# The one-hots of a graph network's segment sums built on ScalarE in place of VectorE

**Trace summary.** One profiled execution on the slowest core, in us unless ns is written; L12 is line 12 of the kernel. 1 busy time (PEld: TensorE's weight loads), 2 busy tenths in 40 slices (PEclk: granted clock), 3 DMA queues, 4 the chain that ended last, 5 costly groups with the idle time before them and its releaser, 6 DMA issues.

```text
span 2387.9 us, 34045 instructions
## 1 busy us (share of the span) xinstructions
PE 1709.8 (72%) x10691; PEld 1424.4 (60%) x10691; DVE 1266.8 (53%) x2063; ACT 538.9 (23%) x666; POOL 1750.2 (73%) x1706
## 2 busy tenths in 40 slices
PE   4788887878888788878766666666666667576664
PEld 3666666767676667666655555555555656555553
DVE  6665665555655565555533334455455445445544
ACT  3223311211221222122141212222221222222122
POOL 4777777777777777777647777777777777777773
PEclk7899998898888898889868778778787787878877
DMA  7232222222222222222222222222222222222221
GB/s 187 80 87 80 83 71 75 69 65 75 72 64 74 72 63 73 75 61 72 58 66 60 58 56 60 55 63 63 56 62 59 58 61 59 60 57 63 62 57 38
DMA packets 157682, 162.98 MB, mean 68 GB/s; under 512 B 62602, under 2 KB 128068, under 8 KB 157500
## 3 DMA queue, kind: packets, MB, share of 16 engines
q0 software_dynamic: 53632, 109.29, 17.5%
q1 hardware_dynamic: 75303, 38.99, 6.0%
q10 hardware_dynamic: 28693, 14.02, 2.1%
HBM read 143.29 MB, written 18.80 MB: 68 GB/s over the span
## 4 chain that ended last, share of the span: by engine, by line
POOL 63%; issue 30%; DMA 4%; PE 2%; DVE 1%; POOLq 1%; ACT 1%; ACTq 0%; SPq 0%; DVEq 0%
POOL gx L710 33%; POOL gx L640 30%; DMA gx<-x_table,ids 1%; DMA ids<-in_ids 1%; DMA base_i_d<-x1T 1%; POOLq L89 0%; DMA x_table<-mid 0%; DMA dst_table<-mid 0%; PE ps L1156 0%; PE ps L1012 0%; PE ps L1133 0%; PE ps L1302 0%; PE ps L1261 0%; DMA w_up<-in_w_up 0%; DMA gx<-src_table,ids 0%
## 5 line engine op out<-in xcount | busy, mean ns | idle before, releaser
L640 POOL DMA_INDIRECT gx<-x_table,ids x832 | 866.8, 1042 | 293.1 <-issue 263.6
L710 POOL DMA_INDIRECT gx<-src_table,ids x832 | 849.2, 1021 | 274.9 <-issue 266.0
L1133 PE MATMUL ps<-onehot,mid 128*128 128x128 f32 x3328 | 398.6, 279 | 6.9 <-DVE mid L1503 6.1
L1133 PEld LDWEIGHTS ps<-onehot,mid 128*128 128x128 f32 x3328 | 391.8, 196 | 13.2 <-DVE mid L1503 6.3
L1221 PE MATMUL ps<-rel_in,ones_bf 1*128 1x512 bf16 x208 | 81.7, 482 | 395.9 <-DMA rel_in<-rel_d 330.6
L1684 DVE TENSOR_TENSOR mid<-ps,gx 128x1024 f32<-128x1024 f32 x104 | 127.4, 1225 | 444.4 <-DMA gx<-src_table,ids 443.0
L1234 PEld LDWEIGHTS ps<-bwin,onehot_t 128*128 128x128 f32 x1664 | 315.0, 291 | 62.5 <-issue 62.3
L1234 PE MATMUL ps<-bwin,onehot_t 128*128 128x128 f32 x1664 | 341.9, 389 | 0.0
L1487 DVE TENSOR_TENSOR prod<-gx,rhat 128x768 f32<-128x768 f32 x104 | 100.1, 963 | 423.5 <-DMA gx<-x_table,ids 423.5
L1056 PEld LDWEIGHTS ps<-w,hid 128*128 128x128 f32 x1664 | 274.3, 251 | 26.8 <-ACT hid L838 22.4
L1056 PE MATMUL ps<-w,hid 128*128 128x128 f32 x1664 | 278.5, 338 | 10.5 <-ACT hid L838 10.3
(11 more groups left out here) (205 smaller groups left out, 1581.4 us busy)
## 6 DMA issues: line engine op xcount, KB each, us to landing
gx<-x_table,ids POOLq DMA_INDIRECT x832
gx<-src_table,ids POOLq DMA_INDIRECT x832, 2.5
emb_in<-emb_d SPq DMA_DIRECT2D x208, 48.0 KB
bwin<-dst_table SPq DMA_DIRECT2D x104, 62.5 KB
emb_d<-onehot_t SPq DMA_DIRECT2D x39, 128.0 KB, 2.7
mid<-in_x_t SPq DMA_DIRECT2D x13, 256.0 KB, 5.8
x_table<-mid ACTq DMA_DIRECT2D x13, 256.0 KB, 5.6
ids<-in_ids SPq DMA_DIRECT2D x208, 8.0 KB
```

Source lines behind the costliest of these rows:

```text
L640: pool.indirect_dma_start(out=gx[s][:, t, :], out_offset=None, in_=x_table, in_offset=bass.IndirectOffsetOnAxis(ap=ids[s][:, t:t + 1], axi ...
L710: pool.indirect_dma_start(out=gx[s][:, t, :], out_offset=None, in_=src_table, in_offset=bass.IndirectOffsetOnAxis(ap=ids[s][:, t:t + 1], a ...
L1133: mm = pe.matmul(ps[:, 6 + s, c * W:c * W + W], mid[s][:, t, c * F:c * F + F], onehot[s][:, t, :], start=(t == 0), stop=(t == TPG - 1))
```

**Starting point.**

| | before |
|---|---|
| time, median of 3 | 2388.15 us |
| profiled execution, span | 2387.9 us |
| GpSimd busy | 1750.2 us (73%) |
| TensorE busy | 1709.8 us (72%) |
| VectorE busy | 1266.8 us (53%) |
| ScalarE busy | 538.9 us (23%) |
| gathers of layer 1 (L640), 832: mean | 1.042 us |
| gathers of layer 2 (L710), 832: mean | 1.021 us |
| one-hots on VectorE (L1443), 208: mean | 1.218 us |
| Relu of 1024 columns on ScalarE (L941), 104: mean | 1.057 us |
| chain that ended last | GpSimd 63%, issue 30% |

**Task.**

```
# layer 1, per edge e
h = silu(emb(length) @ w0 + b0); h = silu(h @ w1 + b1); w = h @ w2 + b2
m[e] = products of w, the gathered xs[src], xv[src] and the direction
agg = segment sum of m by dst;  x1 = layernorm(x + agg @ w_out)
# layer 2, per edge e
m[e] = relu(src_table[src] + dst_table[dst] + attr @ we)
agg = segment mean of m by dst; node update, residual, layer norms
```

**Change tried.** ScalarE builds the one-hot of each group by eight activations, one per tile of 128 columns, that write the absolute value of `rel - column`, and one activation on the 1024 columns that writes relu(1 - that value). In layer 1 it does so at the end of its step for the group, behind the two Silus and the side task; TensorE's segment matmuls get a wait for it. In layer 2 it does so at the start of its step, and a second Relu writes the bf16 copy, which was a cast of the f32 one-hot before. VectorE's comparison goes in both layers. The branch for general inputs keeps VectorE's own one-hots.

```diff
+            def onehot_gaps(n, s):
+                for t in range(TPG):
+                    gap = act.activation(onehot[s][:, t, :], iota_n[:], ACT.Abs,
+                                         bias=rel[:, bass.ds(n * TPG + t, 1)], scale=-1.0)
+                gap.then_inc(onehot_gap, 1)
...
-            def mlp(n, s, r, beside=None):
+            def mlp(n, s, r, beside=None, general_path=False):
...
                 if beside:
                     side(*beside)
+                if live(n, NG) and not general_path:
+                    if live(n - 2, NG):
+                        act.wait_ge(seg_done, n - 1)
+                    if isinstance(n, int) and n == 0:
+                        act.wait_ge(dprep, 11)
+                    onehot_gaps(n, s)
+                    act.wait_ge(onehot_gap, n + 1)
+                    act.activation(onehot[s][:], onehot[s][:], ACT.Relu, bias=1.0,
+                                   scale=-1.0).then_inc(onehot1_built, 1)
...
             def relu(n, s, r, beside=None, general_path=False):
                 if live(n, NG):
-                    act.wait_ge(onehot_built, n + 1)
                     if live(n - 2, NG):
                         act.wait_ge(seg2_done, n - 1)
-                    act.copy(onehot_b[s][:], onehot[s][:])
+                    if not general_path:
+                        onehot_gaps(n, s)
+                        act.wait_ge(onehot_gap, NG + n + 1)
+                        act.activation(onehot_b[s][:], onehot[s][:], ACT.Relu, bias=1.0,
+                                       scale=-1.0)
+                        act.activation(onehot[s][:], onehot[s][:], ACT.Relu, bias=1.0,
+                                       scale=-1.0)
                     act.wait_ge(sums_ready, n + 1)
                     act.activation(hrelu[s][:], sums[s], ACT.Relu).then_inc(relu_done, 1)
...
# TensorE, layer 1, ahead of the segment matmuls of group n-2
+                        pe.wait_ge(onehot1_built, n - 1)
...
# VectorE
-            def build_onehot(n, s):
-                return dve.tensor_tensor(onehot[s][:], along(iota_n[:], 1, TPG),
-                                         along(rel[:, bass.ds(n * TPG, TPG)], 2, W), ALU.is_equal)
...
-                if not general:
-                    build_onehot(n, s)
...
-                        if live(n - 3, NG):
-                            dve.wait_ge(seg2_done, n - 2)
-                        build_onehot(n - 1, o).then_inc(onehot_built, 1)
```

More of the change, by code:

```diff
@@ L355, in gnn_kernel @@
         range_step = sem("range_step")
+        onehot_gap, onehot1_built = sem("onehot_gap"), sem("onehot1_built")
         side2_cnt, side2_means, side2_zstep, side2_stored = (
@@ L363, in gnn_kernel @@
             pair("ids2_loaded"), pair("rel_loaded"), pair("pre_loaded"), pair("gathered2"))
-        rel_spread, onehot_built = sem("rel_spread"), sem("onehot_built")
+        rel_spread = sem("rel_spread")
         gathered_b = pair("gathered_b")
@@ L895, in _ @@
             with act.If(general == 1):
-                run_steps(act, NG, 1, HEAD, mlp)
+                run_steps(act, NG, 1, HEAD, lambda n, s, r: mlp(n, s, r, None, True))
                 node_phase(0)
@@ L932, in side2, with relu @@
                         side2_stored, 16)
-            def relu(n, s, r, beside=None):
+            def relu(n, s, r, beside=None, general_path=False):
                 if live(n, NG):
-                    act.wait_ge(onehot_built, n + 1)
                     if live(n - 2, NG):
                         act.wait_ge(seg2_done, n - 1)
-                    act.copy(onehot_b[s][:], onehot[s][:])
+                    if not general_path:
[5 more added lines that the diff above has]
+                                       scale=-1.0)
                     act.wait_ge(sums_ready, n + 1)
@@ L983, in _ @@
             with act.If(general == 1):
-                run_steps(act, NG, 0, 2, relu)
+                run_steps(act, NG, 0, 2, lambda n, s, r: relu(n, s, r, None, True))
                 last_phase(0)
```

**Effect.** Run time went up by 4.6%.

The changed kernel took 2499.02 us (median of 4 runs, 2497.05 to 2503.86), the kernel before 2389.19 us beside it: a ratio of 1.0461 (95% interval 1.0444 to 1.0479). The forecast was 2343 us.

A forecast was written before the change was run, and what follows sets the result against it. GpSimd's gathers bounded the kernel before; afterwards layer 1 was expected at about 11.0 us a group through TensorE and ScalarE. 2388 - 60 (layer 2 gain) + 15 (layer 1 loss) gave near 2343 us, range 2280 to 2425.

The forecast's parts named there:

- GpSimd sets the pace: Both layers before: eight gathers per group bound the time; VectorE's SBUF-only operations hold them, 0.6 us a group in layer 2.
- The hold goes in layer 1 too: Layer 1 gathers: no longer held by VectorE's one-hot, GpSimd alone would gain perhaps 0.3 to 0.5 us of 10.87 a group.
- The build takes 3.2 to 4.9 us: ScalarE's one-hot per group: eight Abs on 128 columns at 0.27 to 0.48 us apiece, plus a Relu like 1.06 us.
- A new ring: Layer 1, per group: segment matmuls 3.84, one-hot build, Silu 0.69, third MLP product 2.05 us; about 11.0 us expected.
- The strongest way to the other side: Layer 1: Abs at 0.48 us and a microsecond more side work make 12.6 us a group, lose 180 us; about 2505 us.

**Why the prediction was wrong.**

The change closes a ring once per group of layer 1: the segment matmuls (messages by one-hot) free the one-hot buffer, ScalarE builds the next one-hot there and only then runs the Silu behind it in its queue, that Silu feeds TensorE's third MLP product, and the next segment matmuls stand behind that product. The forecast saw this ring and counted it too short.

The main cause: TensorE stands nearly idle while ScalarE works, its granted clock falls to the lower level in that wait or at its end, so that the matmuls behind the wait, which belong to the ring, take 3.28 + 4.12 us instead of the 2.05 + 3.84 us of the forecast. Layer 1 went from 10.88 to 12.42 us a group. Two kernels show the two halves. With the same one-hots on ScalarE but one step later in its queue, so that the ring is open, the time was 2311.37 us (2499.02 with the ring). With the ring left whole, but TensorE kept at its upper clock by doing the first MLP product seven times, it was 2336.15 us, near the forecast of 2343. So of the 183 us by which layer 1 differs between the closed ring and the open one (1291.5 and 1108.1 us from first to last gather), 153 went with the clock.

Point by point:

- **GpSimd sets the pace, and its gathers are held by VectorE's one-hot, whose operands all lie in SBUF, the core's on-chip memory: right.** In layer 2 the forecast was a gain of about 60 us. With layer 2 alone changed the time went from 2390.62 to 2338.18 us; between first and last gather of layer 2 the changed kernel needs 54.6 us less, and its mean gather is 0.955 instead of 1.021 us, which is 55 us over 832 gathers. The Trainium skill ("SBUF — State Buffer", section "SBUF: two separate sides") says that VectorE and GpSimd share a port pair that one of them holds for a whole instruction, VectorE with two SBUF inputs only against a GpSimd operation that reads SBUF. The trace agrees with such a hold: before, a gather that started during the one-hot took 1.58 us, 0.63 too long, and once the one-hot had gone from VectorE the mean gather was 0.955 us, the undisturbed length; the ports themselves no run shows.
- **The hold goes in layer 1 too, worth 0.3 to 0.5 us a group: right in kind, somewhat too large.** With the ring open layer 1 took 1108.1 us, 24 less than before, or 0.23 us a group. The mean gather went only from 1.042 to 1.008 us, for other VectorE operations on SBUF alone still catch gathers: one that started within such an operation took 1.37 us.
- **The build takes 3.2 to 4.9 us: right.** Eight Abs ran in 2.45 us and the Relu in 1.06, together 3.5.
- **A new ring: right, but mis-sized, and this is the step that failed.** The forecast summed 9.8 to 11.5 us, expected about 11.0, and so a loss of some 15 us in layer 1; the ring took 12.42 us and the loss was 159.5. The terms that were off are the matmuls. The third product was taken from one row at 2.05 us, a row at the full clock, though the page before has a mean of 2.68 us a group (278.5 us over 104 groups, line below); in the ring it took 3.28. The segment matmuls took 4.12 instead of 3.84. Together that is 1.51 us a group, slightly more than the whole miss of 1.42 (12.42 against 11.0). With TensorE kept busy the ring was 10.94 us (1138.1 / 104), close to the forecast of 11.0: its other terms held.
- **What was left out.** The sum let TensorE wait a few microseconds per group without a price. Before the change TensorE's granted clock was 0.89 in the mean over layer 1, after it 0.83; with TensorE kept busy, 0.98. In the group looked at, the clock was 1.00 (2.4 GHz) in one group's segment matmuls, 0.78 in the mean over the wait, in which TensorE had 1.84 us of work in 5.7, and 0.50 (1.2 GHz) in the third product behind it. The Trainium skill ("TensorE: Matmul & The Clock Gate", section "HAM oscillation — how this bites in real kernels") describes such a loop, where each wait lets the clock fall and the next burst starts slow. The trace agrees, with those 0.78 and 0.50.
- **The strongest way to the other side** was named with 2505 us (its own terms, 2388 + 180 - 60, give 2508). That lies close to the 2499 measured, but by luck: it blamed a dear Abs (0.48 us) and a microsecond of side work. An Abs cost 0.31 us (2.45 / 8); the matmuls at the lower clock took the time that it gave to the Abs.

How much is the clock's further fall and how much the choice of row? The segment matmuls and the third product in the kernel before:

```profile
L1133 PE MATMUL ps<-onehot,mid 128*128 128x128 f32 x3328 | 398.6, 279 | 6.9 <-DVE mid L1503 6.1
...
L1056 PE MATMUL ps<-w,hid 128*128 128x128 f32 x1664 | 278.5, 338 | 10.5 <-ACT hid L838 10.3
```

Against their means (398.6 / 104 = 3.83 and 2.68 us) the two bursts grew by 0.89 us a group, 92 us over layer 1. The rest of the 1.51 us a group, some 65 us, lies in having taken a row at the full clock for the mean, which had groups at the lower clock in it already.

**What to carry to other kernels.**

When work moves to a near idle engine, follow its queue: what stands behind it there and who waits for that. A build that waits for TensorE and holds back what TensorE needs next closes a ring; here putting it one step later in the same queue opened the ring with the same work on ScalarE (2311 against 2499 us). In a ring with TensorE the matmul terms belong at the clock that TensorE has after the wait which the change brings, not at that of the fastest row; take the mean of the page and the row at the lower clock as bounds (here 2.68 and 3.78 us for the third product, which took 3.28).

**What the runs showed of the hardware that was not expected.**

- More matmuls made the kernel faster: seven first products in place of one took the time from 2499 to 2336 us, as the granted clock of layer 1 rose from 0.83 to 0.98. Sixteen records of the third product took 2.05 us at clock 1.00 and 3.78 us at 0.50.
- A third product of the changed kernel behind 2.50 us of idle time took 3.68 us at a mean clock of 0.53 (601.70 to 605.30 us), nearly as slow as one behind 3.92 us of it (3.78 us at 0.50), though the clock had still been 1.00 through those 2.50 us (599.18 to 601.64 us). Start us, length us, engine, line, operation [idle before]:

```profile
601.68 3.68 PE L1078 MATMUL ps<-w,hid 128*128 128x128 f32 x16 [2.50 <-ACT hid L846]
...
614.66 3.78 PE L1078 MATMUL ps<-w,hid 128*128 128x128 f32 x16 [3.92 <-ACT hid L846]
```

- Eight Abs of 128 columns in a row took 2.45 us, 0.31 us each, though a single record has 0.387 us: neighbours overlap on ScalarE by about 0.09 us.
